# A second raw buffer for the first layer's expert weights, issued three units ahead and before the token rows

**Profiler page.** The page is one execution under the profiler, slowest core; times in us unless marked ns, Lnnn a source line. Parts: engine busy times, 40 slices in busy tenths (PEclk is TensorE's granted clock), DMA queues, the critical chain, the costliest instruction groups (busy, mean ns, idle before and its releaser), DMA issues. The chain is left out here.

```text
span 3410.2 us, 63298 instructions
## 1 busy us (share of the span) xinstructions
PE 3043.8 (89%) x21035; PEld 1947.2 (57%) x21035; DVE 2537.0 (74%) x5828; ACT 2217.3 (65%) x4280; POOL 1618.4 (47%) x1412
## 2 busy tenths in 40 slices
PE   4999999999999999999999949999999999999640
PEld 3444444444444444445444338878878888888640
DVE  3888888888888888888888556666666666666459
ACT  2888878788887878787887625555555555555420
POOL 5455656565656556565656123333333333333223
PEclk7999999999999999999999869999999999999875
DMA  2455555433333333333333147667667766776549
GB/s 89 145 164 172 162 163 171 119 99 80 104 81 99 88 97 88 94 96 83 102 79 94 45 112 154 141 141 155 141 139 155 149 142 145 151 145 141 123 141 316
DMA packets 412527, 435.22 MB, mean 128 GB/s; under 512 B 223016, under 2 KB 313520, under 8 KB 412208
## 3 DMA queue, kind: packets, MB, share of 16 engines
q1 hardware_dynamic: 356432, 346.76, 39.8%
q0 software_dynamic: 51168, 67.68, 9.5%
q10 hardware_dynamic: 4608, 16.78, 1.2%
HBM read 183.93 MB, written 146.15 MB: 97 GB/s over the span
## 5 line engine op out<-in xcount | busy, mean ns | idle before, releaser
L1020 DVE TENSOR_REDUCE peak<-ps 128x1 f32<-128x512 f32 x2048 | 1337.5, 682 | 293.0 <-PE ps L701 292.3
L799 ACT ACTIVATE probs<-ps 128x512 f32<-128x512 f32 x2048 | 1124.3, 611 | 174.8 <-PE ps L711 165.6
L1288 POOL DMA_INDIRECT x<-out,token x270 | 444.5, 1646 | 856.9 <-ACT out L1363 747.9
L1302 PE MATMUL ps_hid<-x_hi,stack 128*128 128x512 f32 (+1 forms) x2304 | 707.8, 391 | 131.5 <-DVE hid L1417 101.4
L711 PE MATMUL ps<-stack 50*128 50x512 f32 x2048 | 785.2, 453 | 3.5 <-DVE peak L1020 2.9
L701 PE MATMUL ps<-stack 48*128 48x512 f32 x2048 | 753.0, 445 | 19.6 <-DMA stack<-qk_lo 13.6
L701 PEld LDWEIGHTS ps<-stack 48*128 48x128 f32 x2048 | 336.5, 188 | 465.9 <-issue 220.2
L1302 PEld LDWEIGHTS ps_hid<-x_hi,stack 128*128 128x128 f32 x2304 | 428.1, 195 | 238.4 <-issue 156.3
L727 PE MATMUL ps_pv<-probs,v 128*17 128x512 f32 x4096 | 545.8, 605 | 1.2 <-ACT probs L799 1.2
L551 POOL DMA_INDIRECT expert_rows<-row,slot x256 | 254.8, 995 | 410.1 <-DVE token L1000 325.8
L1302 PE MATMUL ps_hid<-x_lo,stack 128*128 128x512 f32 (+1 forms) x1152 | 446.9, 388 | 0.0
(11 more groups left out here) (176 smaller groups left out, 4404.9 us busy)
## 6 DMA issues: line engine op xcount, KB each, us to landing
probs<-in_L_ffn_W SPq DMA_DIRECT2D x288, 256.0 KB, 5.0
stack<-qk_hi SPq DMA_DIRECT2D x1024, 64.0 KB, 2.2
expert_rows<-blank SPq DMA_DIRECT2D x81, 520.0 KB, 3.9
probs<-in_L_ffn_W SPq DMA_DIRECT2D x72, 512.0 KB, 7.6
stack<-qk_lo SPq DMA_DIRECT2D x512, 64.0 KB, 2.2
quarters<-expert_rows SPq DMA_DIRECT2D x252, 128.0 KB
xs<-in_L_attn_x SPq DMA_DIRECT2D x32, 512.0 KB, 4.3
x<-row SPq DMA_DIRECT2D x32, 512.0 KB, 3.3
```

Source lines behind the costliest of these rows:

```text
L799: act.activation(probs[:, j % RING, :], ps[it.bank(("cols", s * UNITS + j))][:], ACT.Exp, scale=SCALE).then_inc(s_exp, 1)
L1020: dve.tensor_reduce(peak[s % 2][:, u:u + 1], ps[it.bank(("rows", n))][:], AX.X, ALU.max, negate=True).then_inc(s_max, 1)
L1288: pool.indirect_dma_start(x1_dram, bass.IndirectOffsetOnAxis(ap=token[n % 2][:, t:t + 1], axis=0), out[n % 2][:, t, :], None, bounds_check ...
L1302: last = pe.matmul(ps_hid[f % 2][:, part, 0:cols(n)], w[n % 2][k][:, w_cols], xx[n % 2][:, k, 0:cols(n)], start=i == 0, stop=i == 3 * KT - 1)
```

**Old kernel.**

- time, median of 3 runs: 3407.72 us (3406.1 to 3410.54)
- profiled execution: time, span: 3412.06 us, 3410.2 us
- busy share of the span: PE, PEld, DVE, ACT, POOL: 89%, 57%, 74%, 65%, 47%
- mean granted TensorE clock: 0.957
- expert stage, 2100 to 3120 us (1020 us, whole units): PE busy, clock, DMA share: 965.42 us, 1.00, 0.70
- expert stage, 3160 to 3290 us (130 us, half units): PE busy, clock, DMA share: 86.51 us, 0.82, 0.52

**Computes.**

```python
x = layernorm(x + attention(x, w_qkv, w_proj, b_proj))     # 16384 tokens x 256
logits = x @ Wg.T                                          # 8 experts, top 2
gates = softmax(top_v)                                     # of the two that are taken
h = einsum('ecd,edf->ecf', exp_batches, W1)                # W1: 8 x 256 x 1024
inp, gate = split(h, 2, axis=-1)
h = gelu(inp) * gate
exp_out = einsum('eci,eid->ecd', h, W2)                    # W2: 8 x 512 x 256
x = layernorm(x + segment_sum(contrib, tok))               # contrib = gate number * exp_out
```

**Modification.** A tile `raw1_odd` of the shape of w1's raw buffer is added, and the units take the two buffers in turn, with a semaphore each for the loads. SyncE issues w1 of unit 1 at the start of the stage and w1 of unit 2 when unit 0's is split; then, in unit n, w1 of unit n+3 (waiting, as the load of n+2 did, until w1 of unit n+1 is split, which frees its buffer), w2 of unit n+1, and last the rows of unit n+3.

```diff
--- before.py
+++ after.py
@@ -223,9 +223,9 @@
         self.w1_rows = w1.rearrange("e (a k i) f -> e a i k f", a=QUARTERS, i=BLOCK)
         self.w2_rows = w2.rearrange("e (k p) d -> e p k d", p=P)
 
-    def load_w1(self, engine, e):
+    def load_w1(self, engine, e, raw1, par):
         for a in range(QUARTERS):
-            engine.dma_start(self.raw1[a * BLOCK:(a + 1) * BLOCK], self.w1_rows[e, a]).then_inc(self.s_raw1, 16)
+            engine.dma_start(raw1[a * BLOCK:(a + 1) * BLOCK], self.w1_rows[e, a]).then_inc(self.s_raw1[par], 16)
 
     def load_w2(self, engine, e):
         engine.dma_start(self.raw2, self.w2_rows[e]).then_inc(self.s_raw2, 16)
@@ -469,7 +469,7 @@
             sp.wait_ge(s_pv, n_seq * UNITS)
             sp.wait_ge(s_planned, 2)
             first = plan.weights(sp, 0)
-            weights.load_w1(sp, first)
+            weights.load_w1(sp, first, weights.raw1, 0)
             weights.load_w2(sp, first)
             sp.wait_ge(s_fill, 16 * (EXPERTS * per + 1))
             sp.wait_ge(s_y, 16 * n_seq)
@@ -1210,7 +1210,7 @@
         turned = sb("turned", [P, KT, SEQ])
         x_hi = [sb(f"x_hi{i}", [P, KT, SEQ], F32R) for i in range(2)]
         x_lo = [sb(f"x_lo{i}", [P, KT, SEQ], F32R) for i in range(2)]
-        raw1, raw2 = weights.raw1, weights.raw2
+        raw1, raw2 = [weights.raw1, sb("raw1_odd", [P, KT, 2 * FF])], weights.raw2
         w1_hi, w1_lo, w2_hi, w2_lo = weights.w1_hi, weights.w1_lo, weights.w2_hi, weights.w2_lo
         act_in = [sb(f"act_in{i}", [P, SEQ]) for i in range(2)]
         hid = [sb(f"hid{i}", [P, SEQ]) for i in range(2)]
@@ -1261,22 +1261,22 @@
 
             for n in range(RING_X):
                 load_rows(n)
-            expert = plan.weights(sp, 1)
+            weights.load_w1(sp, plan.weights(sp, 1), raw1[1], 1)
             sp.wait_ge(s_w1, KT)
-            weights.load_w1(sp, expert)
+            weights.load_w1(sp, plan.weights(sp, 2), raw1[0], 0)
             for n in range(n_units):
+                if n + 3 < n_units:
+                    expert = plan.weights(sp, n + 3)
+                    sp.wait_ge(s_w1, (n + 2) * KT)
+                    weights.load_w1(sp, expert, raw1[(n + 3) % 2], (n + 3) % 2)
+                if n + 1 < n_units:
+                    expert = plan.weights(sp, n + 1)
+                    sp.wait_ge(s_w2, n + 1)
+                    weights.load_w2(sp, expert)
                 if n + RING_X < n_units:
                     sp.wait_ge(s_turn, n * KT + KT)
                     sp.wait_ge(s_meta, n + 1)
                     load_rows(n + RING_X)
-                if n + 2 < n_units:
-                    later = plan.weights(sp, n + 2)
-                    sp.wait_ge(s_w1, (n + 2) * KT)
-                    weights.load_w1(sp, later)
-                if n + 1 < n_units:
-                    sp.wait_ge(s_w2, n + 1)
-                    weights.load_w2(sp, expert)
-                    expert = later
             sp.wait_ge(s_add, added_before(n_units))
 
         @block.gpsimd
@@ -1337,8 +1337,8 @@
                     act.copy(x_hi[n % 2][:, k, 0:cols(n)], turned[:, k, 0:cols(n)]).then_inc(s_xhi, 1)
 
             def high_w1(n, k):
-                act.wait_ge(weights.s_raw1, (n + 1) * W1_LOADED)
-                act.copy(w1_hi[n % 2][k], raw1[:, k]).then_inc(s_whi1, 1)
+                act.wait_ge(weights.s_raw1[n % 2], (n // 2 + 1) * W1_LOADED)
+                act.copy(w1_hi[n % 2][k], raw1[n % 2][:, k]).then_inc(s_whi1, 1)
 
             def high_w2(n):
                 act.wait_ge(weights.s_raw2, (n + 1) * W2_LOADED)
@@ -1405,7 +1405,7 @@
 
             def low_w1(n, k):
                 dve.wait_ge(s_whi1, n * KT + (k + 1))
-                dve.tensor_tensor(w1_lo[n % 2][k], raw1[:, k], w1_hi[n % 2][k].bitcast(F32), ALU.subtract).then_inc(s_w1, 1)
+                dve.tensor_tensor(w1_lo[n % 2][k], raw1[n % 2][:, k], w1_hi[n % 2][k].bitcast(F32), ALU.subtract).then_inc(s_w1, 1)
 
             def low_w2(n):
                 dve.wait_ge(s_whi2, n + 1)
@@ -1580,7 +1580,8 @@
         w2_buf = ctx.enter_context(nc.sbuf_tensor("w2_buf", [P, 4, FT * DIM], F32R))
         probs = ctx.enter_context(nc.sbuf_tensor("probs", [P, RING, SEQ], F32))
         weights = Weights(stacks, w2_buf, probs, w1, w2,
-                          ctx.enter_context(nc.semaphore("s_raw1")), ctx.enter_context(nc.semaphore("s_raw2")))
+                          [ctx.enter_context(nc.semaphore(f"s_raw1_{i}")) for i in range(2)],
+                          ctx.enter_context(nc.semaphore("s_raw2")))
         plan = Plan(lambda name, shape, dt=F32: ctx.enter_context(nc.sbuf_tensor(name, shape, dt)), n_tokens, cap)
         attention(nc, x, w_qkv, w_proj, b_proj, w_gate, x1, table, stacks, probs, weights, plan)
         experts(nc, table, weights, plan, x1)
```

**Outcome.** Change in run time: -3.5%.

| | before | after |
|---|---|---|
| time, median of the runs timed together | 3409.13 us (3406.1 to 3415.61) | 3292.53 us (3285.49 to 3293.6) |
| ratio, 95% interval | | 0.9651 (0.9631 to 0.9671) |
| profiled execution: span, mean granted clock | 3410.2 us, 0.957 | 3290.2 us, 0.963 |

The kernel became 3.5% faster: about 119 us by the ratio, 117 us by the two medians. That is more than the forecast 88 us, and by the ratio just beyond the largest gain of the forecast range, 116 us. The wait of the earlier trace rows, 55.5 us between 2060 and 3120 us, has no entry between 2060 and 3060 us in the new kernel. The windows of both kernels that bound the whole and the half units show where the time went.

What follows compares the result with a forecast made beforehand. The prediction took TensorE to bound the expert stage, stopping once a unit because w1 was late. Gains of 55.5 us (whole units) and 40 us (half units), 95 us, less 7 us, gave 3320 us, range 3292 to 3362.

Steps and rivals of the forecast that it cites:

- the sum: Expert stage: 55.5 us from whole units plus 40 us from half units, 95 us, less 7 us for new waits.
- the whole units' term: Whole units of the expert stage: nearly all of TensorE's 55.5 us standing still for VectorE's product comes back.
- A whole unit earlier: SyncE's loads in the expert stage: w1 is issued one whole unit earlier, which takes out its wait; no separate size.
- The half units' term: Half units: w2's single raw buffer keeps a loop of about 11.3 us; 5 us gained in each of eight, 40 us.
- The 7 us kept back for new waits: Expert stage: 7 us of the 95 us gain left to new waits for w2 and rows.
- The strongest case for a slower kernel: Rows behind 1.5 MB of weights delay VectorE: 1.5 us lost in each of 72 units, about 3515 us; slower 0.05.

**Why the prediction was right in direction and mechanism, and too small.**

The step that failed is the sum. The forecast added 55 us for the whole units and 40 us for the half units, and took 7 us off for new waits; the profiles show 69 and 48, and no loss beside them. The largest miss is the whole units' term, which took the idle time listed for TensorE as the whole price of its stops.

**Cause, confirmed and narrowed.** The forecast said that w1 was late because SyncE issued it behind the token rows, and that ScalarE's and VectorE's program order passed this wait on to products that did not need w1, so that TensorE stopped once a unit. That is the cause. In the kernel before, w1 was issued 5.6 to 7.2 us after its buffer came free (median 5.7 over 56 whole units; 0.2 after), and ScalarE waited 256.8 us for it in 1000 us. With the order of issue changed (w1, w2, rows) and nothing else, the kernel took 3299.85 us against 3418.73 us, ratio 0.9646 (0.962 to 0.9672), beside 0.9651 (0.9631 to 0.9671) for the whole change. Moving only w1 ahead of the rows gave 0.9661 (0.9629 to 0.9693).

**"A whole unit earlier" was not needed.** The forecast gave two reasons for the gain in one sentence, the earlier issue by one unit and the new order, and did not ask what either would do alone. Once the order is changed, the second buffer has no gain that the timed runs can tell (0.9651 with it, 0.9646 without); in the profiles the half units take 100 us with it and 106 us without. Without the new order the buffer brings 2.0%, ratio 0.9796 (0.9766 to 0.9826), because then w2, with one buffer and last in line, is the late load: ScalarE waited 206.8 us for it in 1000 us.

**The whole units' term was too small: 55 us forecast, 69 us measured.** The forecast took the listed idle time of TensorE, 55.5 us between 2060 and 3120 us. The stretch is a little longer (1133 us), and 57 us of idle time went: 1133.00 - 1073.82 = 59.2 us before, 1064.00 - 1061.84 = 2.2 us after. The other 12 us left the busy time, 1073.82 to 1061.84 us for the same work at a granted clock of 1.00 in both. Matmuls overlap in the trace, which TensorE's timeline after shows:

```profile
2504.41 0.63 PE L1302 MATMUL ps_hid<-x_hi,stack 128*128 128x512 f32 x2
2504.87 0.40 PE L1302 MATMUL ps_hid<-x_lo,stack 128*128 128x512 f32 x1
```

Two matmuls start in 0.46 us, 0.23 us apart, and each lasts about 0.40 us. At a stop the last one runs out alone, and the 0.17 us that the next would have overlapped are counted as busy, though they are lost. The first pair after a stop is also slower, 0.71 us in this row of the kernel before against 0.63 us above:

```profile
3094.95 0.71 PE L1302 MATMUL ps_hid<-x_hi,stack 128*128 128x512 f32 x2 [1.17 <-DVE hid L1417]
```

Over the 54 stops for VectorE's product in the whole units, 0.17 and about 0.07 us each are an estimate of 13 us, near the 12. The profile models where a matmul ends, so how the 69 us divide into idle and busy is less certain than the 69 us. The Trainium skill says, in Perfetto Trace Analysis, section Identifying the Most-Contended Engine, that TensorE's matmul busy share is no good measure of how close it is to its limit, because matmuls are pipelined; this trace agrees: the same work counts 12 us less busy time when it runs without stops.

**The half units' term was too small: 40 us forecast, 48 us measured.** The forecast held that w2's single buffer would keep each half unit at a loop of about 11.3 us (2.7 us to split w2, 1 us to the next issue, 7.6 us to landing), and counted 5 us gained in each of eight units; it was 6. The loop was real, but shorter: where ScalarE still waited for w2, it was 10.3 us from one cast to the next (2.3 us to split, 1.1 us to the issue, 6.9 us to the next cast), and w2's median landing fell from 7.6 to 5.9 us. Only three of the nine casts waited for w2, 3.3 us in all, so the loop was not the only limit; on average w2 was issued every 10.4 us. A part of the gain that the forecast did not name is the clock. Before, TensorE stood still 5 to 8 us in seven of the half units, and its mean granted clock over them was 0.84, where 1.00 is 2.4 GHz and 0.50 is 1.2 GHz; after, with stops of at most 3.0 us, it is 0.97. Of the 48 us, 33 are idle time (45.7 to 12.4 us) and 15 are busy time (102.30 to 87.61 us). Most of the 15 is the clock: in the trace 128x256 matmuls start 0.12 us apart at the upper level and 0.22 us at the lower, and some 130 fewer of the 696 run at the lower, an estimate of 13 us. The Trainium skill says, in TensorE: Matmul & The Clock Gate, section HAM oscillation, that waits for loads in every tile slow the matmuls that follow; these windows agree, with 0.84 and 0.97.

**The 7 us kept back for new waits were not needed.** The strongest case for a slower kernel was that rows behind 1.5 MB of weights would land late. With w1 and w2 ahead of the rows, no wait of VectorE's transposes waiting for rows stands among the waits of the whole units, and between 2100 and 3000 us TensorE was busy without a gap. The DMA engines had room: their share rose from 0.70 to 0.78.

Of the 31 us between forecast and result, 14 are the whole units, 8 the half units, 7 this reserve, and about 2 us an earlier start of the stage, which is luck as far as the runs show.

**What to carry to other kernels.**

Where one engine issues several streams of loads in program order, list for each load when its buffer comes free and when it is really issued; a load that stands behind another stream's wait is late by that wait, and changing the order costs no memory. Try the order before the second buffer: here it gave 3.5% alone, and the buffer alone 2.0%. When TensorE's stops are added up from a trace, add the overlap lost at each stop and the slower clock after long ones.

**What was not expected of the hardware.**

More DMA traffic at a time did not make w2's load slower: in the whole units the DMA share rose from 0.70 to 0.78, and the median landing of w2's 512 KB over the kernel fell from 7.6 to 5.9 us. With only w1 moved ahead of the rows it was 5.8 us between 2100 and 3000 us, against 7.9 us before in the same stretch; with the order w1, w2, rows and one buffer it was 6.7 us, at a DMA share of 0.80. Why it fell was not tried. TensorE also held a granted clock of 1.00 over 900 us without one idle gap.
